# Vision tower on eight cores: tiles 0 and 1 run half a stage ahead of tiles 2 and 3, the row scale comes from the variance, VectorE adds the value bias

## The chip, the cores and the metric

The kernel runs on the eight cores of one Trainium2 chip. Each core computes 8 of the 64 images and holds all weights; no data passes between cores. The metric is the device time of one execution, in microseconds (us), of the slowest core. The five engines of a core are TensorE (PE in the profile; its weight loads are PEld), VectorE (DVE), ScalarE (ACT), GpSimd (POOL) and SyncE (SP), which here only issues transfers. Each works through its own instructions in order, and they wait for each other through semaphores.

## The reference

A small vision transformer in float32. In words, with `LN` for a layer norm without gain:

```python
h = patches(x) @ W + b + pos                       # 36 patches and a class token: 37 rows an image, 192 wide
h = h + attention(LN(h))                           # 12 heads of 64, biases on q, k, v and out, causal softmax
h = h + bitlinear_ffn(LN(h))                       # 8-bit rows, ternary weights, see below
h = h + rope_attention(LN(h))                      # 12 heads of 16, weights erf(score) + 1 in place of exp, causal
x = LN(h)                                          # a second stream
x = x + attention(LN(x) * g1 + b1)                 # 12 heads of 16, full softmax
x = x + moe(LN(x) * g2 + b2)                       # router, top 2 of 8 experts of 768, gelu
out = h + x

def bitlinear(x, w, g):
    x_norm = x * rsqrt(mean(x * x) + 1e-6) * g
    scale = 127 / max(max(abs(x_norm)), 1e-5)      # one scale a row
    x_q = clip(round(x_norm * scale), -128, 127) / scale
    w_q = clip(round(w / mean(abs(w))), -1, 1) * mean(abs(w))
    return x_q @ w_q.T
# ffn: up, gate = split(bitlinear(x, w_in, g_in)); bitlinear(silu(gate) * up, w_out, g_out)
```

The kernel keeps both streams, `h` and `x1`.

## The kernel before

**Tiles.** The 8 images of a core are 4 tiles of 2 images, 74 rows each. A tile has rows on partitions; for a projection it is transposed by TensorE and copied out by ScalarE into `xf`, in which tiles 0 and 1 are half 0 and tiles 2 and 3 half 1. Tile i owns the accumulator banks 2i and 2i+1.

**Stages.** Patch embedding; attention 0; the quantised feed-forward layer; attention 1 (rotary, erf); attention 2; router; then the eight experts, 48 blocks of 128 hidden columns over all 296 rows. Before the experts everything is done tile by tile or half by half.

**What sets the order.** A table `ORDER` (line 50) holds for each engine a list of steps, such as `oproj0.2`: the output projection of attention 0 for tile 2. Each engine issues its steps in exactly that order, and an instruction that waits holds everything behind it on its engine. A step named `qk0.1` runs queries and keys of half 0 (the function `odd` maps tiles 1 and 3 to halves 0 and 1).

**The steps that the prediction speaks of.**
- Attention 0: `queries_keys0` (TensorE L524 and L525, 24 matmuls of 148 columns a half), copied out as QT by ScalarE (L872) and as KT by VectorE (L1155); scores (L571, L575); VectorE subtracts the row maximum (L1172, L1178), ScalarE takes exp (L889), TensorE transposes (L600), ScalarE copies to Pt (L894). Values: TensorE L528 and L529, ScalarE copies to V (L882), GpSimd adds the bias (L397). Weighted sum L612, normalised by VectorE (L1205, L1210), transposed (L619), output projection L628, residual L1218, mean and variance L1113 and L1115.
- Ternary weights: ScalarE sums magnitudes (`quant_sum`, L856) and scales (`quant_scaled`, L862), VectorE rounds and clips (`quant_round`, L1196, L1200).
- Feed-forward rows: VectorE applies the layer norm to y (L1119), GpSimd multiplies by g_in (L424), ScalarE sums squares (L931), GpSimd forms the root (L411, L414), VectorE takes the maximum and scales (L1232 to L1247), ScalarE rounds (L936), VectorE L1258 makes the integer rows. Hidden rows: gate and product (L950, L1266), GpSimd multiplies by g_out (L430), and again root, maximum, rounding (L962, L1277), `down` (L662), residual L1282.
- Attention 1 and 2: transposes of the normed rows L514, projections L524 to L529, scores L717 and L741, weighted sums L680 (24 matmuls of 17 columns for a pair of tiles appear as 48 records), output transposes L688, output projections L695, causal weights L1316.
- Experts: ScalarE rounds weights to the high part (L985, L988), GpSimd forms the low part (L447, L452, L453); experts 0 and 1 are prepared during attention 1 and 2. Router logits L756, transposes of the residual L817, first expert matmuls L782.

Weights arrive through SyncE's queue in the order patches, w1 in five parts, the ternary layer's w_in and w_out, wo1, rotary tables, w3, router tables, experts.

## Time and profile before

| | us |
|---|---|
| median of 3 runs (lowest, highest) | 262.86 (262.24, 263.07) |
| the profiled execution | 262.23 |
| its span, first to last instruction, core 6 | 260.4 |
| spans of the eight cores | 256.8 to 260.4 |

| engine | busy us | share |
|---|---|---|
| TensorE | 223.9 | 86% |
| VectorE | 155.1 | 60% |
| ScalarE | 125.9 | 48% |
| GpSimd | 114.3 | 44% |

The profile is of one execution on core 6. All later times are counted from the start of its span.
### The profile page before, as it was taken

To read this page: it belongs to the slowest core of one execution; us is meant where nothing else is said; L and a number is where in the kernel's file an instruction comes from. 1 tells how busy PE (TensorE), PEld (TensorE's weight loads), DVE (VectorE), ACT (ScalarE), POOL (GpSimd) and SP (SyncE) were. 2 spreads that over 40 slices of the span, in tenths; PEclk is the share of its full clock that TensorE was granted. 3 is DMA by queue.
4 is the path that set the end of the run, shared out by engine and by line. 5 is a ranking of instruction groups with operands and counts; after the bars stand their busy time and mean duration, and the time that the engine had idled before them with its cause. 6 is when DMAs were issued, how large, how long until landed. Compare 5 with 4: busy or idle time off the path is not lost.

```text
span 260.4 us, 4548 instructions; the slowest of 8 cores (256.8 to 260.4 us)
## 1 busy us (share of the span) xinstructions
PE 223.9 (86%) x1690; PEld 197.6 (76%) x1690; DVE 155.1 (60%) x369; ACT 125.9 (48%) x279; POOL 114.3 (44%) x157
## 2 busy tenths in 40 slices
PE   0967899899984669898889999949979999999994
PEld 0847758659961368696778999938979999999993
DVE  0043160129888845753964381596277899997574
ACT  1001137457159541913024992105766887685551
POOL 4175008050278621490540063161696888983000
PEclk9997799999999559999679995575879999999999
DMA  6999599500000000005000004100034442400001
GB/s 141 213 240 309 112 264 279 225 1 3 4 3 0 0 0 3 1 0 213 1 0 3 0 3 173 41 1 0 3 102 148 176 178 86 161 1 1 3 0 35
DMA packets 6677, 20.35 MB, mean 78 GB/s; under 512 B 1320, under 2 KB 3048, under 8 KB 6336
## 3 DMA queue, kind: packets, MB, share of 16 engines
q1 hardware_dynamic: 5840, 18.64, 22.8%
q0 software_dynamic: 384, 0.84, 2.0%
q10 hardware_dynamic: 432, 0.59, 0.9%
q8 instruction: 13, 0.21, 0.4%
q14 instruction: 8, 0.07, 0.1%
HBM read 19.84 MB, written 0.23 MB: 77 GB/s over the span
## 4 chain that ended last, share of the span: by engine, by line
PE 72%; DVE 11%; DMA 7%; ACT 3%; SPq 2%; issue 2%; POOL 1%; DVEq 0%; ACTq 0%; POOLq 0%
PE ps L782 13%; DMA w<-in_w_dram 7%; PE ps L524 6%; PE ps L680 6%; PE ps L525 5%; PE ps L791 3%; PE ps L528 3%; PE ps L529 3%; PE ps L796 3%; PE ps L792 3%; PE ps L795 3%; PE ps L793 3%; PE ps L612 3%; PE ps L741 2%; PE ps L717 2%; PE ps L600 2%
## 5 line engine op out<-in xcount | busy, mean ns | idle before, releaser
L1425 DVE TENSOR_TENSOR gl<-graw,gh 128x296 fp32r<-128x296 f32 x48 | 39.4, 821 | 9.6 <-ACT gh L1079 8.6
L447 POOL TENSOR_TENSOR e1l<-est,e1h 128x768 fp32r<-128x768 f32 x16 | 30.2, 1907 | 24.0 <-ACT e1h L985 23.9
L782 PE MATMUL ps<-xT,e1h 128*128 128x296 f32 x144 | 36.5, 318 | 0.0
L524 PE MATMUL ps<-xf,w 128*128 128x148 f32 x108 | 26.2, 328 | 4.2 <-DMA w<-in_w_dram 2.0
L1073 ACT ACTIVATE graw<-ps 128x296 f32<-128x296 f32 x48 | 20.1, 419 | 18.8 <-PE ps L782 18.7
L782 PE MATMUL ps<-xT,e1l 128*128 128x296 f32 x96 | 28.9, 311 | 0.0
L782 PEld LDWEIGHTS ps<-xT,e1h 128*128 128x128 f32 x144 | 26.7, 205 | 0.2 <-issue 0.2
L525 PE MATMUL ps<-xf,w 128*128 128x148 f32 x108 | 25.6, 324 | 0.0
L524 PEld LDWEIGHTS ps<-xf,w 128*128 128x128 f32 x108 | 20.0, 221 | 5.2 <-ACT xf L846 2.6
L379 POOL TENSOR_TENSOR vare<-mv,eps_ln 74x1 f32<-74x1 f32 x24 | 5.5, 229 | 40.6 <-DVE mv L1115 40.3
L1418 DVE TENSOR_TENSOR graw<-graw,ps 128x296 f32<-128x296 f32 x48 | 21.6, 452 | 2.7 <-PE ps L808 2.7
L1079 ACT CAST gh<-graw 128x296 fp32r<-128x296 f32 x48 | 20.9, 435 | 3.0 <-DVE graw L1418 2.1
L525 PEld LDWEIGHTS ps<-xf,w 128*128 128x128 f32 x108 | 20.0, 220 | 0.0
L782 PEld LDWEIGHTS ps<-xT,e1l 128*128 128x128 f32 x96 | 19.5, 203 | 0.0
L1172 DVE TENSOR_REDUCE peak<-ps 74x12 f32<-74x888 f32 x8 | 8.6, 1075 | 18.0 <-PE ps L575 9.9
L680 PEld LDWEIGHTS ps<-V,Pt 74*74 74x74 f32 x192 | 17.6, 184 | 2.0 <-DVE Pt L1316 1.9
L680 PE MATMUL ps<-V,Pt 74*74 74x17 f32 x192 | 17.8, 243 | 1.5 <-DVE Pt L1316 1.5
L397 POOL TENSOR_TENSOR V<-V,bv_t 74x768 f32<-74x768 f32 x4 | 6.7, 1679 | 26.1 <-ACT V L882 26.1
L453 POOL TENSOR_TENSOR e<-est,e 128x384 fp32r<-128x384 f32 x16 | 17.2, 1076 | 0.0
L791 PE MATMUL ps<-gh,e 128*128 128x296 f32 x48 | 15.6, 325 | 1.4 <-DVE gl L1425 1.4
L504 PE MATMUL ps<-wtok,xp 128*74 128x192 f32 x48 | 9.9, 376 | 6.4 <-DMA xp<-in_x_dram 6.4
L796 PE MATMUL ps<-gl,e 128*128 128x296 f32 x48 | 14.6, 304 | 0.0
(194 smaller groups left out, 533.9 us busy)
## 6 DMA issues: line engine op xcount, KB each, us to landing
est<-in_moe_dram SPq DMA_DIRECT2D x8, 768.0 KB, 4.7
est<-in_moe_dram SPq DMA_DIRECT2D x8, 576.0 KB, 5.7
...
```

Source lines behind the costliest of these rows:

```text
L447: nc.gpsimd.tensor_tensor(e1l[:, c, :], raw, e1h[:, c, :].bitcast(F32), ALU.subtract).then_inc(W["el"], 1)
L453: nc.gpsimd.tensor_tensor(e2[:, k, D + K1:2 * D], raw[:, :, 0:K0], e2[:, k, 0:K0].bitcast(F32), ALU.subtract).then_inc(W["el"], 1)
L524: nc.tensor.matmul(ps[:, bank, a:a + HALF], w[:, 0, c:c + 128], xf[:, 0, at], start=True, stop=False)
L525: return nc.tensor.matmul(ps[:, bank, a:a + HALF], w[:, 1, c:c + 128], xf[:, 1, at], start=False, stop=True)
L680: mm = nc.tensor.matmul(ps[0:R, 2 * i, n * (HE + 1):(n + 1) * (HE + 1)], Pt1[:, i, n * R:(n + 1) * R], V1[:, i, n, :], start=True, stop=True)
L782: mm = nc.tensor.matmul(ps[:, j % 4, 0:N], wt, xT[:, k, :], start=(n == 0), stop=(n == 4))
L791: nc.tensor.matmul(ps[:, 4, 0:N], w2[:, k, 0:K0], high, start=first, stop=False)
L796: mm = nc.tensor.matmul(ps[:, 5, 0:N], w2[:, k, K0:D + K1], low, start=False, stop=last)
L1073: nc.scalar.activation(graw[:, j % RING, :], ps[:, j % 4, 0:N], ACT.Gelu).then_inc(X["gelu"], 1)
L1079: nc.scalar.copy(gh[:, j % 3, :], graw[:, j % RING, :]).then_inc(X["gh"], 1)
L1418: nc.vector.tensor_tensor(graw[:, j % RING, :], graw[:, j % RING, :], ps[:, 6 + j // FM % 2, 0:N], ALU.mult).then_inc(X["gate"], 1)
L1425: nc.vector.tensor_tensor(gl[:, j % 3, :], graw[:, j % RING, :], gh[:, j % 3, :].bitcast(F32), ALU.subtract).then_inc(X["gl"], 1)
```

## The change

All names below are steps of the table. The computation is the same but for rounding.

1. **The order.** Tiles 0 and 1 go through each stage ahead of tiles 2 and 3 by about half a stage, from attention 0 to the router. Projections run by half as before; what stands between them is new. Experts 0 and 1 are prepared earlier (`high0`, `low0` in attention 0; `high1`, `low1` in attention 1). ScalarE sums the magnitudes of the ternary weights before it copies QT, and VectorE rounds these weights before it normalises tile 0. The values of attention 0 are projected before the scores of tile 0.
2. **The row scale of the quantised layer.** The layer norm's output has mean 0 and a variance that follows from the variance v of its input: 1/sqrt(mean(y*y) + 1e-6) times the norm's factor is 1/sqrt(v*(1 + 1e-6) + 1e-11). VectorE forms v*(1+1e-6) + 1e-11 (one value a row), GpSimd takes the power -0.5, VectorE computes (h - mean) * g_in in one instruction. GpSimd's addition and power for the norm, VectorE's L1119, GpSimd's L424 and ScalarE's sum of squares L931 go for this layer.
3. **Elementwise work moved to VectorE.** The product with g_out (L430 of GpSimd) and the value bias: VectorE reads the values from the accumulator, adds the bias and writes V, in place of ScalarE's L882 and GpSimd's L397.

```diff
@@ ORDER, tensor (two of its lines)
-        qk0.1 scores0.01 turn0.0 qk0.3 turn0.1 quant.0 scores0.23 weight0.01 turn0.23 oturn0.0 weight0.2 oproj0.0 oturn0.1
+        qk0.0 turn1.23 val0.01 scores0.0 qk0.1 scores0.1 turn0.0 val0.2 quant.0 turn0.1 val0.3 weight0.01 scores0.23
...
@@ pool
-            def values_bias(i):
-                pool.wait_ge(A0["vo"], i + 1)
-                if i == 0:
-                    pool.wait_ge(IN["bias"], 32)
-                nc.gpsimd.tensor_tensor(V[:, i, :, 0:HD], V[:, i, :, 0:HD],
-                                        bv_t[:, :].rearrange("p (n e) -> p n e", n=NH), ALU.add).then_inc(A0["vb"], 1)
...
-            def root(k, i):
...
+            def root_rows(i):
+                pool.wait_ge(F["var1"], i + 1)
+                nc.gpsimd.tensor_tensor(rms[0][:, i:i + 1], rq[0][:, i:i + 1], halfneg[:, :], ALU.pow).then_inc(F["rms1"], 1)
+
+            def root_hidden(i):
+                pool.wait_ge(F["ss2"], i + 1)
+                nc.gpsimd.tensor_tensor(rq[1][:, i:i + 1], ss[1][:, i:i + 1], eps_rms[:, :], ALU.add
...
-            def rows_gain(i):
...
-                nc.gpsimd.tensor_tensor(xn[:, i % 2, :], y[:, i, 0:D], g_in[:, :], ALU.mult).then_inc(F["xn"], 1)
-
-            def hidden_gain(i):
...
-                nc.gpsimd.tensor_tensor(zn[:, i % 2, :], z[:, i % 2, :], g_out[:, :], ALU.mult).then_inc(F["zn"], 1)
...
@@ tensor
             def weighted0(i):
                 pe.wait_ge(A0["pt"], 2 * i + 2)
-                pe.wait_ge(A0["vb"], i + 1)
+                pe.wait_ge(A0["vo"], i + 1)
...
@@ scalar
-            def values_out0(i):
-                b = 4 + 2 * (i % 2)
-                act.wait_ge(A0["v"], i + 1)
-                nc.scalar.copy(V[:, i, :, 0:HD].rearrange("p (b n) e -> p b n e", b=2),
-                               ps[0:R, b:b + 2, 0:VH].rearrange("p b (n e) -> p b n e", n=6)).then_inc(A0["vo"], 1)
...
-            def rows_act(i):
...
-                nc.scalar.activation(t1[:, i % 2, :], y[:, i, 0:D], ACT.Square, scale=float(D) ** -0.5,
-                                     accum_out=ss[0][:, i:i + 1]).then_inc(F["ss1"], 1)
...
@@ vector, end of residual0
                 ln_stats(L2, i, h)
-
-            def at_turn0(i):
...
+                dve.wait_ge(*after(L2, "mv", i))
+                nc.vector.tensor_scalar(rq[0][:, i:i + 1], mv[:, i, 1:2], 1.0 + EPS_RMS, EPS_LN * EPS_RMS, ALU.mult, ALU.add
+                                        ).then_inc(F["var1"], 1)
+
+            def values_out0(i):
+                b = 4 + 2 * (i % 2)
+                dve.wait_ge(A0["v"], i + 1)
...
+                nc.vector.tensor_tensor(V[:, i, :, 0:HD].rearrange("p (b n) e -> p b n e", b=2),
+                                        ps[0:R, b:b + 2, 0:VH].rearrange("p b (n e) -> p b n e", n=6),
+                                        bv_t[:, :].rearrange("p (b n e) -> p b n e", b=2, n=6), ALU.add).then_inc(A0["vo"], 1)
...
-            def rows_scaled(i):
+            def rows_centred(i):
...
+                nc.vector.scalar_tensor_tensor(xn[:, i % 2, :], h[:, i, :], mv[:, i, 0:1], g_in[:, :], ALU.subtract, ALU.mult
+                                               ).then_inc(F["xn"], 1)
                 dve.wait_ge(F["xn"], i + 1)
                 largest(0, i, xn[:, i % 2, :])
...
             def hidden_scaled(i):
+                dve.wait_ge(F["z"], i + 1)
+                if i >= 2:
+                    dve.wait_ge(F["t2"], i - 1)
+                nc.vector.tensor_tensor(zn[:, i % 2, :], z[:, i % 2, :], g_out[:, :], ALU.mult).then_inc(F["zn"], 1)
                 dve.wait_ge(F["zn"], i + 1)
                 largest(1, i, zn[:, i % 2, :])
```

Three places of the new order. First ScalarE at the start of attention 0, before: queries of half 0 go to QT right behind the first copies, and the magnitudes of the ternary weights (wq_in, wq_out) come behind exp and V.

```order
L846 COPY xf<-ps 128x2x74 x2
L872 ACTIVATE QT<-ps,bqk 128x148 x6
L846 COPY xf<-ps 128x2x74 x2
L889 ACTIVATE prob<-prob 74x444 x2
L882 COPY V<-ps 74x12x64 x2
L856 ACTIVATE wq_in,wsum<-win_in 128x2048
L856 ACTIVATE wq_out,wsum<-wout_in 128x768
L889 ACTIVATE prob<-prob 74x444 x2
```

The same place of ScalarE now.

```order
L792 COPY xf<-ps 128x2x74 x4
L802 ACTIVATE wq_in,wsum<-win_in 128x2048
L802 ACTIVATE wq_out,wsum<-wout_in 128x768
L818 ACTIVATE QT<-ps,bqk 128x148 x6
L826 ACTIVATE prob<-prob 74x444 x2
L818 ACTIVATE QT<-ps,bqk 128x148 x6
```

The magnitudes stand ahead of QT, so QT and with it the scores of tile 0 wait for the transfers of win_in and wout_in. The copies of V are gone from ScalarE.

Then TensorE at the end of attention 1, before: Pt are the weights of attention 1, O its outputs, y the normed rows for attention 2; the pair of L524 rows is the start of attention 2's projections.

```order
L688 MATMUL ps<-ident,O_150 128x74 x4
L695 MATMUL ps<-proj,OT_151 74x192 x4
L680 MATMUL ps<-V_147,Pt_149 74x17 x24
L688 MATMUL ps<-ident,O_150 128x74 x2
L695 MATMUL ps<-proj,OT_151 74x192 x2
L688 MATMUL ps<-ident,O_150 128x74 x2
L695 MATMUL ps<-proj,OT_151 74x192 x2
L514 MATMUL ps<-ident,y 128x74 x4
L524 MATMUL ps<-xf,w_121 128x148
```

The same place of TensorE now, from the scores of tiles 2 and 3 on.

```order
L663 MATMUL ps<-Qz_143,KT_146 74x296
L473 MATMUL ps<-ident,y 128x74 x4
L483 MATMUL ps<-xf,w_121 128x148
...
L488 MATMUL ps<-w_121,xf 74x192
L626 MATMUL ps<-V_147,Pt_149 74x17 x24
L634 MATMUL ps<-ident,O_150 128x74 x2
L684 MATMUL ps<-key_cols,query_rows 74x444
```

Attention 2's projections of tiles 0 and 1 (L483 to L488) now stand ahead of attention 1's weighted sums of tiles 2 and 3 (L626), and attention 2's scores (L684) begin before attention 1's output projections of tiles 2 and 3.

Last VectorE in the feed-forward layer, before: from the gate product z of tile 1 to that of tile 2.

```order
L1266 SCALAR_TENSOR_TENSOR z<-ps,dscale_95,sg 74x512
L1232 TENSOR_REDUCE amax_88<-zn 74x1
L1240 TENSOR_SCALAR amaxc_90<-amax_88,rms_86 74x1
L1243 RECIPROCAL arec_92<-amaxc_90 74x1
L1244 TENSOR_SCALAR dscale_96<-amaxc_90,w_79 74x1
L1247 SCALAR_TENSOR_TENSOR qscale_94<-arec_92,rms_86 74x1
L1258 TENSOR_SCALAR q_113<-t_112 74x192
L1266 SCALAR_TENSOR_TENSOR z<-ps,dscale_95,sg 74x512
```

VectorE now, from the gate product of tile 0 on.

```order
L1181 SCALAR_TENSOR_TENSOR z<-ps,dscale_95,sg 74x512
L1188 TENSOR_TENSOR zn<-z,g_out 74x512
L1140 TENSOR_REDUCE amax_88<-zn 74x1
L1174 TENSOR_SCALAR q_113<-t_112 74x192
L1181 SCALAR_TENSOR_TENSOR z<-ps,dscale_95,sg 74x512
L1188 TENSOR_TENSOR zn<-z,g_out 74x512
L1140 TENSOR_REDUCE amax_88<-zn 74x1
```

A product with g_out (L1188) stands behind each gate product; it was GpSimd's.

## Rows read from the trace of the kernel before

**Rows 1.** Stretch table, core 6; columns as in its head.

```profile
core 6: us, PE busy (x) PEld busy (x) DVE busy (x) ACT busy (x) POOL busy (x), PEclk, DMA share, GB/s
31.20:61.30 30.10, 28.00 (x260) 20.15 (x259) 10.32 (x18) 16.91 (x32) 8.64 (x6) 1.00 0.58 170
61.30:94.60 33.30, 24.18 (x203) 18.31 (x201) 28.94 (x89) 20.11 (x49) 17.49 (x37) 0.86 0.00 1
94.60:117.40 22.80, 21.42 (x164) 19.91 (x165) 12.02 (x23) 8.41 (x14) 10.30 (x12) 0.91 0.00 1
117.40:133.90 16.50, 13.61 (x95) 10.83 (x93) 10.25 (x32) 3.10 (x8) 4.49 (x10) 0.79 0.24 84
133.90:157.00 23.10, 22.63 (x255) 21.79 (x255) 12.83 (x26) 16.96 (x33) 7.70 (x11) 1.00 0.00 1
157.00:170.70 13.70, 13.70 (x89) 12.65 (x89) 6.16 (x23) 2.39 (x7) 2.96 (x6) 0.50 0.29 102
170.70:178.90 8.20, 3.95 (x30) 3.21 (x28) 6.73 (x22) 1.23 (x6) 4.04 (x8) 0.70 0.00 0
178.90:256.50 77.60, 76.17 (x508) 72.68 (x508) 59.57 (x115) 53.59 (x125) 45.87 (x37) 0.94 0.20 72
```

**Rows 2.** Stretch table of the feed-forward layer's end and what follows.

```profile
85.40:98.50 13.10, 9.05 (x48) 7.06 (x47) 7.98 (x29) 6.25 (x14) 5.12 (x11) 0.50 0.00 0
```

**Rows 3.** The issue of wout_in and its landing; columns: duration ns, start us.

```profile
L332 SPq DMA_DIRECT2D wout_in<-in_wout_dram x1: 741/741/741, 16.9 to 16.9; - x1
...
DMA to landing us min/median/max: 17.0/17.0/17.0
```

**Rows 4.** Timeline of ScalarE, 30 to 45 us; start, duration, engine, line, tiles.

```profile
31.43 0.94 ACT L872 ACTIVATE QT<-ps,bqk 128x148 f32<-128x148 f32 x3 [5.97 <-PE ps L525]
...
41.55 1.91 ACT L856 ACTIVATE wq_in<-win_in 128x2048 bf16<-128x2048 f32 x1
...
44.19 0.19 ACT L856 ACTIVATION_READ_ACCUMULATOR wq_out<-wout_in 128x1 f32 x1
```

**Rows 5.** Timeline of VectorE: first normalisation, start of the ternary rounding, what follows it.

```profile
61.30 0.22 DVE L1205 RECIPROCAL rden<-ps 74x12 f32<-74x12 f32 x1
...
63.55 1.21 DVE L1196 TENSOR_SCALAR win_in<-win_in 128x2048 f32<-128x2048 f32 x1
...
66.88 0.22 DVE L1205 RECIPROCAL rden<-ps 74x12 f32<-74x12 f32 x1
```

**Rows 6.** Timeline of TensorE, starts that mark the stages.

```profile
32.42 0.63 PE L571 MATMUL ps<-key_cols,query_rows 71*74 71x444 f32 x2 [0.77 <-ACT QT L872]
...
35.44 0.87 PE L528 MATMUL ps<-w,xf 128*74 128x384 f32 x2
...
40.66 0.94 PE L600 MATMUL ps<-ident,prob 74*74 74x74 f32 x12
...
94.63 0.86 PE L524 MATMUL ps<-xf,w 128*128 128x148 f32 x2
...
114.24 3.31 PE L680 MATMUL ps<-V,Pt 74*74 74x17 f32 x48
...
133.91 0.52 PE L524 MATMUL ps<-xf,w 128*128 128x148 f32 x2 [0.43 <-ACT xf L846]
```

**Rows 7.** Groups of GpSimd and VectorE; count, busy us, mean ns, idle before.

```profile
L430 POOL TENSOR_TENSOR zn<-z,g_out 74x512 f32<-74x512 f32 x4 | 5.0, 1262 | 2.4 <-DVE z L1266 2.3
L1129 DVE SCALAR_TENSOR_TENSOR y<-x,mv,gains 74x192 f32<-74x192 f32 x8 | 3.6, 448 | 0.1
```

**Rows 8.** Timeline of TensorE: the last weighted sum, in the stretch at half clock.

```profile
163.76 3.15 PE L680 MATMUL ps<-V,Pt 74*74 74x17 f32 x24
```

**Rows 9.** Timeline of VectorE and GpSimd, 169 to 175 us.

```profile
169.71 0.61 DVE L1129 SCALAR_TENSOR_TENSOR y<-x,mv,gains 74x192 f32<-74x192 f32 x2
...
173.74 2.52 POOL L460 TENSOR_TENSOR hx<-h,x 74x192 f32<-74x192 f32 x4
173.86 1.27 DVE L1129 SCALAR_TENSOR_TENSOR y<-x,mv,gains 74x192 f32<-74x192 f32 x2
```

206 lines of the change are left out of this document (74 added, 132 removed).

## The prediction

> **What bounds the kernel now.** I read the stretch table first. From 178.9 us to 256.5 us the experts run; TensorE is busy for 76.17 of 77.6 us, and the change touches nothing there [rows 1]. So the question is only when the router's last logits are out, 178.9 us before. Between 31.2 and 178.9 us the same table shows four kinds of limit. Up to 61.3 us and again from 94.6 to 117.4 us and from 133.9 to 157.0 us TensorE is nearly full (28.00 of 30.10, 21.42 of 22.80, 22.63 of 23.10). In the feed-forward layer (61.3 to 94.6) VectorE is, 28.94 of 33.30, and TensorE has 9.1 us without work. From 117.4 to 133.9 neither is full: the path goes around through norms of single tiles. From 157.0 to 170.7 TensorE is busy all the time, but at a granted clock of 0.50, its lower level of 1.2 GHz. Idle TensorE over the seven stretches is 147.7 - 127.5 = 20.2 us. That, and the half clock, is all that a new order can win.
>
> The chain of waits confirms it: it stays on TensorE but for the feed-forward layer and the two places with norms. The timeline of TensorE then gives marks to count from [rows 6]: scores of tile 0 at 32.42, projections of attention 1 at 94.63, the first weighted sums of attention 1 at 114.24, projections of attention 2 at 133.91.
>
> **The start: ScalarE waits for the ternary weights.** The magnitudes now stand ahead of QT. wout_in is issued at 16.9 and lands 17.0 later, at 33.9 [rows 3]. The magnitudes take from 41.55 to 44.38, 2.8 us, and QT twice 0.94 [rows 4]. So QT is complete at 33.9 + 2.8 + 1.9 = 38.6, and the scores of tile 0 start there and not at 32.42: 6.2 us late. Cover is the value projection of tiles 0 and 1, moved ahead, 35.44 to 40.66 = 5.2 us [rows 6]; it can start near 32.2 and ends at 37.4. TensorE loses 1.2 us more than before. From there the work is before's in another order: the projections of half 1 cover softmax of tile 0. The scaled ternary weights come at 56 us, since ScalarE is free for them as soon as tile 1's Pt is copied, and their rounding (63.55 to 66.88, 3.3 us [rows 5]) fits before the first normalisation. I get that normalisation at 59.5 and not at 61.3: -1.8 us. If the router's small tables land after 49 us, ScalarE stands behind them and this is lost; transfers had drained by then in every core I looked at.
>
> **The value bias.** ScalarE loses 4 copies and GpSimd 4 additions, VectorE gains 4 reads of 768 columns from the accumulator (its nearest row, 448 ns for 192 columns [rows 7], scaled gives 1.8 us at most; I take 1), at a time when it is busy for 10.32 of 30.10 us [rows 1]. I cost it at nothing; GpSimd's addition and its hop leave the path to the weighted sum, which does not wait for it either. Between -0.5 and +1 us.
>
> **The feed-forward layer.** VectorE bounds it, so its list is what counts. The ternary rounding is out of the stretch: -3.3. In come the products with g_out. GpSimd needs 1262 ns for one [rows 7]; VectorE's nearest is 448 ns for 192 columns with two operands of SBUF [rows 7], so 512 columns lie between 0.45 and 448 x 512 / 192 = 1.2 us; I take 0.65, near the lower one, since a fixed part of the 448 does not grow with the columns. Only two of them lie before the mark: +1.3. Row scale: the norm's application goes, one product of the same kind comes, and a one-value instruction of 0.2 us a tile: +0.8. Two softmax passes of tiles 2 and 3 come in, and the end of the hidden rows of tiles 2 and 3 goes behind the mark; I take the two as equal, to 2 us either way. The 4.4 us in which VectorE stood still (33.3 - 28.9) were waits for a root or a rounding of a tile; with other tiles between I keep 3.5, and lose 1 to GpSimd (next part). So 33.3 - 3.3 + 1.3 + 0.8 - 0.9 + 1.0 = 32.2 from the first normalisation; projections of attention 1 start at 59.5 + 32.2 = 91.7, and with a copy of ScalarE standing in the way at 92.2: -2.4 us against 94.63. TensorE is idle for more of that time than before, so it starts them at half clock as before [rows 2].
>
> What hangs over this part is GpSimd. It now prepares expert 0 here, six instructions of 0.6 to 1.9 us, and the trace has a place where GpSimd adds two rows of SBUF while VectorE multiplies two: the pair of VectorE takes 1.27 us, and 0.61 alone [rows 9]. The Trainium skill ("SBUF — State Buffer", section "SBUF: two separate sides") calls the port that the two share an exclusive lock, which a VectorE instruction with two SBUF inputs needs against a GpSimd instruction that reads SBUF; by that rule, the trace agrees, 1.27 against 0.61. By the rule each collision could cost as much as the GpSimd instruction; by the row 0.66 a pair. The 1.0 in the sum goes by the row.
>
> **Attention 1.** From the projections to the end of the weighted sums of tiles 0 and 1 and the projections of half 1 the set of TensorE's steps is the same; before it took 94.6 to 117.4, 22.8 us, nearly full [rows 1]. New in it: the hidden chain of tiles 2 and 3 is still on VectorE beside it, so TensorE waits about 1.6 us for the masked weights and for the last rows; and the weighted sums, small matmuls, now stand with gaps around them. In before, such a stretch ended in half clock (117.4 to 133.9 shows 0.79 with 13.61 busy). Half the cost of one such drop over the projections of half 1 is 1.7. So 92.2 + 22.8 + 1.6 + 1.7 = 118.3: +0.9 against 117.4.
>
> **Attention 1 to 2: the gain.** Before, all four tiles' outputs and norms lay between 117.4 and 133.9. Now tiles 0 and 1 need two output projections (1.9 us), then VectorE's residual, norm, second norm and gain for two tiles (5 us), both beside the scores of tiles 2 and 3: I take 7.0. Projections of attention 2 start at 125.3 and not at 133.91: -8.6. Still open behind them are the weighted sums and output projections of tiles 2 and 3; a pair of weighted sums is 3.3 us (114.24 [rows 6]), with the outputs 5.1. Net -3.5.
>
> **The end.** Before, 133.9 to 178.9 took 45.0 us. All of its TensorE work stays. From 170.7 on TensorE is idle for 4.25 of 8.20 us, since the norms of tiles 2 and 3 end together on VectorE, where the second pair takes 1.27 us beside GpSimd [rows 1, 9]; with tile 2 done earlier only tile 3 is left: -0.8. The half clock from 157.0 to 170.7, where a weighted sum takes 3.15 us and not 1.65 [rows 6, 8], I expect again: transposes and weighted sums still stand in a row there.
>
> **Sum.** -3.5 - 0.8 = -4.3 us for the last logits: 174.6 and not 178.9. Experts unchanged. The profiled execution took 262.23, of which its span is 260.4; it becomes 257.9. The median of the runs shown is 0.6 above the profiled one, 262.86, so I predict 258.5.
>
> **Rivals.**
> - *The clock stays up.* TensorE has fewer gaps after 118 us. If the stretch like 157.0 to 170.7 ran at 1.00, its 13.7 us would lose some 6. For: the gaps before it shrink. Against: in before it fell at 157.0 after 23 us in which TensorE was 98% busy, so gaps were not the cause there, small matmuls were. 252.5 us.
> - *The order buys idle time and pays it in clock.* Two more drops, one over each half-1 projection and one weighted-sum pair behind it, at about 2 us each beyond what I count. For: the new order alternates small matmuls with waits in both attentions. Against: large projections follow at once. 262.5 us. The Trainium skill ("TensorE: Matmul & The Clock Gate", section "HAM oscillation — how this bites in real kernels") says that gaps between bursts of matmuls send the clock down again; by that rule this rival would hold, and the trace agrees at 117.4 to 133.9, with 13.61 busy of 16.50 and a clock of 0.79 [rows 1].
> - *Slower: GpSimd holds VectorE.* Place: the feed-forward layer and attention 1, where VectorE is the bound and GpSimd forms the low parts of experts 0 and 1, 14 us in all. Price: up to 1.9 us for each two-operand instruction of VectorE that meets one. From four such meetings on, with the 1.2 us lost at the start, the gain of 4.3 is gone; at six it is +2. 264.5 us. Against: root and maximum instructions have one operand, and half of the low parts fall beside reads of the accumulator.
> - *The change does not do what it says:* tile 3 ends as late as before since VectorE, in order, serves tiles 0 and 1 first. Then the end does not move, and this falls together with 262.5.
>
> **How the numbers follow.** Chances: forecast 0.48, clock stays up 0.20, paid in clock (or no lead) 0.20, slower 0.12. This kernel's runs differ by 0.3%, 0.8 us, so a change under that can't be told from none. Faster by more: the first two and 0.08 of the third, 0.76; within: 0.12; slower: 0.12. The forecast's own range is 255.5 to 260.5 (the feed-forward bounds of 2 us and the bias). The 8 in 10 range reaches down to the clock case and up to the third: 252.5 to 263.5.
>
> **What would show it.** Scores of tile 0 start near 38.6 behind a wait of ScalarE for the ternary weights; first normalisation near 59.5; projections of attention 1 near 92.2, those of attention 2 near 125.3 with weighted sums behind them; last logits near 174.6, the experts' 77.6 us unchanged. VectorE instructions with two SBUF operands near their lone durations. The forecast is wrong if the projections of attention 2 start after 129, if the experts' stretch changes by over 1 us, or if the clock table shows no half-clock stretch near the end.

## The result: 2.3% slower, where the forecast said 1.7% faster

The changed kernel takes 269.25 us, median of four runs (267.78 to 272.55), beside 262.58 us (262.24 to 263.07) for the kernel before, run with it. The ratio is 1.0234, 95% interval 1.0182 to 1.0285. The forecast was 258.5 us in a range of 252.5 to 263.5, so it was wrong in sign. All ratios and spans here leave out the executions in which a die has a lower clock, or whose time is over 1.5% above the fastest of the same kernel, which is why the plain median of a kernel can lie well above what its ratio says.

The profiled execution took 268.8 us, its slowest core 267.0. The page of that core (busy time and share of the span by engine; then two rows of its slices, the second the granted clock of TensorE in tenths):

```profile
span 267.0 us, 4523 instructions; the slowest of 8 cores (262.3 to 267.0 us)
...
PE 227.5 (85%) x1690; PEld 200.0 (75%) x1690; DVE 168.4 (63%) x381; ACT 122.2 (46%) x267; POOL 98.3 (37%) x133
...
PE   2969859999785588819889999994989999999994
...
PEclk9988968999979559956999858965599999999999
...
PE 61%; DVE 18%; DMA 7%; SPq 5%; ACT 3%; issue 3%; POOL 2%; DVEq 0%; ACTq 0%
```

The stretch table. Its first stretch begins at the first projection. Its bounds 59.5, 95.3, 135.2 and 187.8 are the events that stand in [rows 1] at 61.3, 94.6, 133.9 and 178.9; 119.8 is where the projections of half 1 begin. In [rows 1] the last stretch ends with the experts' last matmul, in the last row but one here with the last instruction, so the last row gives the stretch to the experts' last matmul again:

```profile
core 6: us, PE busy (x) PEld busy (x) DVE busy (x) ACT busy (x) POOL busy (x), PEclk, DMA share, GB/s
17.70:59.50 41.80, 37.29 (x281) 29.45 (x282) 16.74 (x32) 14.69 (x30) 5.50 (x10) 0.88 0.61 183
59.50:95.30 35.80, 26.96 (x224) 20.40 (x220) 30.26 (x91) 20.22 (x42) 12.89 (x20) 0.84 0.12 40
95.30:119.80 24.50, 17.06 (x129) 15.31 (x130) 18.27 (x29) 9.49 (x16) 10.86 (x14) 0.78 0.01 2
119.80:135.20 15.40, 13.73 (x76) 11.74 (x76) 9.43 (x24) 3.31 (x7) 4.38 (x9) 0.85 0.24 90
135.20:157.70 22.50, 21.76 (x222) 20.40 (x222) 12.90 (x34) 9.25 (x20) 3.24 (x8) 0.87 0.01 1
157.70:187.80 30.10, 25.74 (x208) 23.29 (x209) 15.86 (x46) 9.71 (x26) 5.27 (x12) 0.73 0.00 1
187.80:267.00 79.20, 74.60 (x508) 70.97 (x507) 61.54 (x118) 53.70 (x126) 46.90 (x37) 0.97 0.21 74
187.80:263.11 75.31, 74.59 (x508) 70.97 (x507) 60.19 (x115) 53.30 (x125) 46.90 (x37) 0.97 0.21 74
```

Read it against the marks of the forecast. First normalisation 59.5 (59.5 forecast). Projections of attention 1 at 95.3 (92.2). Projections of half 1 start at 120.0 and end at 128.2 (118.3 forecast for their end). Projections of attention 2 at 135.2 (125.3). Last logits near 187.8 (174.6). The experts took 75.3 us to their last matmul, and 77.60 before [rows 1], where the granted clock was 0.94 and not 0.97: they were not unchanged.

The third row is the one to stop at: TensorE is busy for 17.06 of 24.50 us, where in before it was nearly full from the projections of half 0 to the end of those of half 1. The waits of the whole span say who it waited for (engine and line, what it waited for, total us, times, longest):

```profile
PE ps L473 <- DVE y L1023: 9.3, 4, 5.5
```

Four waits of transposes for normalised rows come to 9.3 us in the whole span; the longest, 5.5 us, is the one in this stretch. VectorE's and GpSimd's timelines there (start, duration, engine, line, what is written and read):

```profile
107.39 0.38 DVE L1023 TENSOR_SCALAR y<-h,mv,rstd 74x192 f32<-74x192 f32 x1 [0.93 <-POOL rstd L381]
...
112.23 3.56 POOL L427 TENSOR_TENSOR e1l<-est,e1h 128x768 fp32r<-128x768 f32 x2
112.30 6.61 DVE L1023 TENSOR_SCALAR y<-h,mv,rstd 74x192 f32<-74x192 f32 x1 [0.71 <-POOL rstd L381]
115.76 0.58 POOL L432 TENSOR_TENSOR e<-est,e 128x192 fp32r<-128x192 f32 x1
116.30 0.99 POOL L433 TENSOR_TENSOR e<-est,e 128x384 fp32r<-128x384 f32 x1
117.25 0.58 POOL L432 TENSOR_TENSOR e<-est,e 128x192 fp32r<-128x192 f32 x1
117.80 0.98 POOL L433 TENSOR_TENSOR e<-est,e 128x384 fp32r<-128x384 f32 x1
```

The same instruction took 0.38 us for tile 2 and 6.61 us for tile 3. It ended at 118.91, when GpSimd's series of six instructions for expert 1 ended (118.78). GpSimd is quiet beside the first of the two (its next instruction is at 110.70). On the seven other cores it took 3.68 to 3.69 us and ended behind the first two instructions of the series, which take 3.56.

**All cores, not one.** The eight cores of a kernel start their first projection at different times and fall into half clock at different places, so one core is a poor ruler. From here on each number for a stretch is the median over the eight cores of the profiled execution, read from TensorE's and VectorE's timelines of each. A is the first projection of attention 1, B that of its half 1, C that of attention 2. "Span" is the median span of the cores over all the executions that the ratios use.

| kernel | first norm. at | norm. to A | A to B | B to C | C to last logits | last logits at | span |
|---|---|---|---|---|---|---|---|
| before | 58.2 | 33.4 | 13.6 | 25.9 | 47.1 | 178.2 | 258.3 |
| changed | 59.6 | 36.2 | 21.5 | 14.8 | 52.7 | 184.8 | 263.9 |
| forecast (core 6) | 59.5 | 32.7 | 33.1 for A to C | | 49.3 | 174.6 | |

Against before, the changed kernel loses 1.4 us to the first normalisation, 2.8 in the feed-forward layer, wins 3.2 in attention 1 (36.3 for 39.5) and loses 5.6 behind C, where it does more: the sum, 6.6, is the difference of the last logits. The 1.4 is the least certain of them: the first normalisation lies between 56.5 and 61.3 us on the cores before and between 57.7 and 61.2 on those of the changed kernel, and counted from each core's first projection the two medians are 40.2 and 40.3. From the last logits to the experts' last matmul the median is 76.5 us before and 75.3 now, so 1.2 us come back there, and the spans differ by 5.6.

Half clock is not what grew behind the first normalisation. From there to the last logits, twice the missing share of the clock times the length of each stretch gives 39 us at the lower level on core 6 before [rows 1], and 49 us here. But core 6 was one of the two cores with the least of it before; the medians over the eight cores are 46 and 47 us. From the first projection to the first normalisation they are 3 and 7 us.

### The profile page after: what moved, and what is told of

The parts are those of the page before. It is cut to its first block, busy times and chain, and to the rows that moved or that the text cites. A ratio compares the mean times of both kernels' runs of the same rounds, so it can differ in the third digit from the quotient of the medians.

```text
span 267.0 us, 4523 instructions; the slowest of 8 cores (262.3 to 267.0 us)
## 1 busy us (share of the span) xinstructions
PE 227.5 (85%) x1690; PEld 200.0 (75%) x1690; DVE 168.4 (63%) x381; ACT 122.2 (46%) x267; POOL 98.3 (37%) x133
## 4 chain that ended last, share of the span: by engine, by line
PE 61%; DVE 18%; DMA 7%; SPq 5%; ACT 3%; issue 3%; POOL 2%; DVEq 0%; ACTq 0%
PE ps L728 13%; DMA wout_in<-in_wout_dram 7%; PE ps L483 6%; PE ps L484 5%; PE ps L626 4%; PE ps L737 3%; PE ps L574 3%; DVE y L1023 3%; PE ps L738 2%; PE ps L742 2%; PE ps L739 2%; PE ps L741 2%; SPq L328 2%; PE ps L488 2%; PE ps L487 2%
## 5 line engine op out<-in xcount | busy, mean ns | idle before, releaser
L1345 DVE TENSOR_TENSOR gl<-graw,gh 128x296 fp32r<-128x296 f32 x48 | 40.3, 840 | 7.1 <-ACT gh L983 6.0
L728 PE MATMUL ps<-xT,e1h 128*128 128x296 f32 x144 | 35.6, 312 | 0.0
L483 PE MATMUL ps<-xf,w 128*128 128x148 f32 x108 | 29.4, 362 | 2.2 <-ACT xf L792 1.4
L484 PE MATMUL ps<-xf,w 128*128 128x148 f32 x108 | 28.1, 350 | 0.0
L728 PEld LDWEIGHTS ps<-xT,e1h 128*128 128x128 f32 x144 | 25.9, 199 | 0.2 <-issue 0.2
L483 PEld LDWEIGHTS ps<-xf,w 128*128 128x128 f32 x108 | 22.9, 251 | 3.3 <-ACT xf L792 2.3
L484 PEld LDWEIGHTS ps<-xf,w 128*128 128x128 f32 x108 | 22.5, 246 | 0.0
L792 ACT COPY xf<-ps 128x148 f32<-128x148 f32 x12 | 3.2, 281 | 38.0 <-PE ps L473 38.0
L626 PE MATMUL ps<-V,Pt 74*74 74x17 f32 x192 | 16.8, 237 | 1.4 <-ACT Pt L831 0.9
L626 PEld LDWEIGHTS ps<-V,Pt 74*74 74x74 f32 x192 | 16.4, 174 | 2.0 <-ACT Pt L831 1.2
L473 PE MATMUL ps<-ident,y 74*128 74x74 f32 x32 | 5.9, 287 | 11.7 <-DVE y L1023 9.3
L826 ACT ACTIVATE prob<-prob 74x444 f32<-74x444 f32 x16 | 8.7, 572 | 13.5 <-DVE prob L1082 13.5
L902 ACT CAST e1h<-est 128x768 fp32r<-128x768 f32 x16 | 13.2, 835 | 3.7 <-DVE wq_out L1104 3.5
```

Of the source, the lines that this page charges most:

```text
L483: nc.tensor.matmul(ps[:, bank, a:a + HALF], w[:, 0, c:c + 128], xf[:, 0, at], start=True, stop=False)
L484: return nc.tensor.matmul(ps[:, bank, a:a + HALF], w[:, 1, c:c + 128], xf[:, 1, at], start=False, stop=True)
L626: mm = nc.tensor.matmul(ps[0:R, 2 * i, n * (HE + 1):(n + 1) * (HE + 1)], Pt1[:, i, n * R:(n + 1) * R], V1[:, i, n, :], start=True, stop=True)
L728: mm = nc.tensor.matmul(ps[:, j % 4, 0:N], wt, xT[:, k, :], start=(n == 0), stop=(n == 4))
L902: nc.scalar.copy(e1h[:, c, :], raw1[:, c * FF:(c + 1) * FF]).then_inc(W["eh"], 1)
L1345: nc.vector.tensor_tensor(gl[:, j % 3, :], graw[:, j % RING, :], gh[:, j % 3, :].bitcast(F32), ALU.subtract).then_inc(X["gl"], 1)
```

## The experiments

Sixteen kernels ran, each with the kernel before beside it on the same chip. Two questions came first: is the 6.61 us a wait for GpSimd, and does the late start cost?

**GpSimd's series behind the norm.** ScalarE's rounding of expert 1, on which the series waits, goes behind the copy of tile 3's turned rows:

```
- erf1.1 turn3_out.2 high1.0123 turn3_out.3
+ erf1.1 turn3_out.2 turn3_out.3 high1.0123
```

> The changed kernel, but ScalarE rounds the four parts of expert 1 behind the copy of tile 3's turned rows and not ahead of it, so GpSimd's six instructions for that expert cannot begin before VectorE has normalised tile 3's rows. Theory A (the port): that one VectorE instruction, 6.61 us on the slowest core and 3.69 on the seven others, stands in the changed kernel because GpSimd's series runs back to back beside it; here it takes 0.37 again, the projections of half 1 start 3 to 6 us earlier, and the time is 263 to 265 us (269.25 for the changed kernel). Theory B: the time is lost to something else and the next wait takes it up (half clock, the output of the projections): 268 to 269.5 us with a short instruction. Theory C: the series now meets other VectorE instructions or holds up the sum of the keys on GpSimd: the instruction is short, the time 265.5 to 268.

Measured: the instruction takes 0.37 to 0.38 us on all eight cores, A to B falls from 21.5 to 18.6, the span from 263.9 to 261.1 us. Only one time can be compared, 263.67 us, so there is no interval; the stretches carry the verdict. Theory A holds, at 2.9 us.

**The form of the instruction.** In the changed kernel, the same norm written with two tensor operands:

```
- nc.vector.tensor_scalar(dst, src, mv, rstd, ALU.subtract, ALU.mult)
+ nc.vector.scalar_tensor_tensor(dst, src, mv, rstd.to_broadcast([R, D]), ALU.subtract, ALU.mult)
```

> The changed kernel, its norm ahead of attention 1 written as an instruction with two tensor operands in SBUF (rows, and the root spread over the columns) in place of one operand and two values of a row. Everything else stands as in the changed kernel, GpSimd's series beside tile 3's norm too. Theory A (any VectorE instruction that needs what the two share waits until the series has a gap): it takes 3.3 to 3.7 us on most cores again and 6.2 to 6.6 on a few. Theory B (only the form with one operand is held for the whole series; a form with two is held by single instructions, as the 1.01 us of the row product shows): 0.4 to 2.2 us, and the time falls 2 to 3 us.

Measured: 3.79 us on seven cores and 6.70 on one, 0.41 where GpSimd is quiet; ratio 1.031 (1.025 to 1.037). Theory A, each time 0.1 us above its range: the form does not matter, the series does.

**Queries ahead of the magnitudes.**

```
- turn1_out.23 magnitude.0 qk0_out.0 exp0.0
+ turn1_out.23 qk0_out.0 magnitude.0 exp0.0
```

> The changed kernel, but ScalarE copies the queries of half 0 ahead of the magnitudes of the ternary weights, so it does not wait for their transfer with QT behind it. Theory A (the start lost time): scores of tile 0 begin without the 3.15 us of waiting and at full clock; the first normalisation comes 2 to 4 us earlier after the first projections than in the changed kernel (41.8 us there), and the time is 265.5 to 267.5 us. Theory B: ternary weights then come later and VectorE or the feed-forward layer waits for them, so nothing is won: 268.5 to 270 us.

Measured: ratio 1.0014 (0.9962 to 1.0065), span 258.5 us. The first normalisation is at 56.1 and not 59.6, or 37.1 us behind the first projection and not 40.3, as theory A said. The time fell by more than theory A asked for. The profiled execution shows 3.8 us at the last logits and the median of its cores is 260.1 us; where the other 1.6 us of the median span are won no trace shows. The rows show the start. In the changed kernel ScalarE waits for the transfer of wout_in, then takes QT; TensorE waits 3.15 us for it and then runs at half clock until 42.5 (24 matmuls of scores in 1.80 us, and projections in pairs at 0.70):

```profile
31.58 1.91 ACT L802 ACTIVATE wq_in<-win_in 128x2048 bf16<-128x2048 f32 x1 [4.33 <-DMA wout_in<-in_wout_dram]
...
34.31 1.73 ACT L818 ACTIVATE QT<-ps,bqk 128x148 f32<-128x148 f32 x6
...
36.10 1.02 PE L527 MATMUL ps<-key_cols,query_rows 71*74 71x444 f32 x2 [3.15 <-ACT QT L818]
37.05 1.80 PE L531 MATMUL ps<-KT,QT 64*74 64x74 f32 x24
38.78 0.86 PE L483 MATMUL ps<-xf,w 128*128 128x148 f32 x2
39.43 0.70 PE L484 MATMUL ps<-xf,w 128*128 128x148 f32 x2
```

With QT first (core 0 of that kernel) there is no wait and no half clock at this place, and the magnitudes wait for their transfer with nobody behind them:

```profile
27.54 1.77 ACT L818 ACTIVATE QT<-ps,bqk 128x148 f32<-128x148 f32 x6
30.91 1.91 ACT L802 ACTIVATE wq_in<-win_in 128x2048 bf16<-128x2048 f32 x1 [1.59 <-DMA wout_in<-in_wout_dram]
...
33.49 1.02 PE L531 MATMUL ps<-KT,QT 64*74 64x74 f32 x24
34.45 0.52 PE L483 MATMUL ps<-xf,w 128*128 128x148 f32 x2
```

**Both at once.**

> The changed kernel with both mends at once: queries of half 0 copied ahead of the magnitudes, and GpSimd's series for expert 1 behind tile 3's norm. Alone, the first took the middle of the cores' spans from 263.9 us to about 258.8, the second to about 261.0. Theory A (two separate losses): the gains add, middle of the cores' spans near 256, time 258.5 to 260.5 us, so the order itself does win 2 to 4 us against the kernel before. Theory B: both fill the same wait before the projections of half 1, or the clock takes one of them back: time 261.5 to 263.5 us.

Measured: ratio 0.9944 (0.9907 to 0.9981), span 255.6 us, first normalisation 55.0, A to B 18.7. The gains add. The order is now faster than before, but A still comes 35.9 us behind the first normalisation, and not 32.7.

**The arithmetic alone.** The changed functions with the old kernel's order of tiles:

```
- qk0.0 turn1.23 val0.01 scores0.0 qk0.1 scores0.1 turn0.0 val0.2 quant.0 ...
+ qk0.0 turn1.23 scores0.01 val0.01 turn0.0 qk0.1 turn0.1 quant.0 val0.23 ...
```

> Parts two and three of the change alone: row scale from the variance, product with g_out and value bias on VectorE, but the order of tiles and of expert parts as in the kernel before. Theory A (only the order loses): the shorter way from residual to row scale wins 1 to 3 us in the feed-forward layer against the kernel before, 260 to 262 us. Theory B (the arithmetic loses, since VectorE bounds the layer and gets four products of 0.69 us more): 264 to 266 us, and most of the loss of the changed kernel is not its order.

Then the same with the products with g_out back on GpSimd:

```
+ def hidden_gain(i): ... nc.gpsimd.tensor_tensor(zn, z, g_out, ALU.mult)
- nc.vector.tensor_tensor(zn, z, g_out, ALU.mult)
```

> The old order with the new row scale and value bias, but the products with g_out back on GpSimd. With them on VectorE the stretch from the first normalisation to the projections of attention 1 took 35.6 us, against 33.3 in the kernel before. Theory A (the four products of 0.69 us on the engine that bounds the layer are the loss): the stretch falls to 31.5 to 33 us and the time to 260.5 to 262 us. Theory B (the loss lies in the new way to the row scale, or in the root that now follows the variance): the stretch stays at 35 us or more, the time at 263.5 to 265.

And the kernel before with the value bias on VectorE and nothing else changed:

> The kernel before with one part of the change: value bias and copy out of the accumulator in one VectorE instruction a tile, none on ScalarE and GpSimd. Theory A: ScalarE, which stands behind the magnitudes and four copies, is freed, and the first normalisation comes 1 to 1.5 us earlier after the first projections; 261 to 262 us. Theory B: VectorE gets four instructions of about 1 us between its softmax work and what TensorE waits for, so nothing or 0.5 us is lost; 262.5 to 263.5 us.

Measured: arithmetic alone 1.0096 (1.0048 to 1.0144) with 35.6 us from the first normalisation to A; with the products back on GpSimd 1.0000 (0.9963 to 1.0036) and 33.2; value bias alone 1.0014 (0.998 to 1.0048) and 33.3. So the value bias and the new row scale together are worth nothing that an interval of 0.4% shows, and in the old order the four products cost VectorE 2.4 us. Of the first of these theory A fell: the shorter way wins nothing, and the time is theory B's, though at 1.0 of 2.3% the arithmetic is less than the "most of the loss" that theory B claimed. Theory A of the second held. Of the bias theory B held: nothing is won, with 58.8 and not 58.2 for the first normalisation, within the spread of the cores.

**The same products in the new order.** With both mends, products on GpSimd:

```
- low0.3 root1.2 root2.01 root1.3 rstd3.01 root2.23
+ low0.3 root1.2 gated.0 root2.0 gated.1 root2.1 root1.3 rstd3.01 gated.2 root2.2 gated.3 root2.3
```

> The changed kernel with both mends, and besides with the products with g_out on GpSimd, the hidden maxima a little later in VectorE's list. Theory A (VectorE bounds the layer in the new order too): 2 to 3 us less than with both mends alone, the stretch from the first normalisation to the projections of attention 1 near 33 us. Theory B (tiles 0 and 1 alone have no other tile's work that covers GpSimd's 1.26 us and the low parts of expert 0): no gain or 1 to 2 us more.

Measured: ratio 1.0089 (1.0055 to 1.0124), 36.7 us to A where both mends alone have 35.9. Theory B: in the new order the products belong on VectorE, in the old one on GpSimd. The maxima of tiles 0 and 1 also stand later in VectorE's list here, and that part was not tried by itself.

**What makes the feed-forward layer long.** Four tries on it. Tile 1's rows turned earlier, on the changed kernel:

```
- turn3.0 rturn.3 up.3 turn3.1 proj1.0
+ turn3.0 rturn.3 turn3.1 up.3 proj1.0
```

> The changed kernel, but TensorE turns tile 1's rows for attention 1 ahead of tile 3's product with the first ternary weights, and ScalarE copies them ahead of tile 3's gate. In the changed kernel VectorE had these rows at 92.5 us and ScalarE's copy came at 95.0. Theory A: the first projections of attention 1 start 0.7 to 2 us earlier and the time falls by as much, 267.3 to 268.6 us. Theory B: the gate of tile 3 comes later by as much, VectorE's hidden rows of tiles 2 and 3 are late for attention 1, nothing is won: 269 to 270 us.

Tile 0's product with the ternary weights ahead of tile 2's output projection, on both mends:

```
- rturn.0 oproj0.2 up.0 rturn.1
+ rturn.0 up.0 oproj0.2 rturn.1
```

> The changed kernel with both mends, and TensorE does tile 0's product with the first ternary weights ahead of tile 2's output projection of attention 0, VectorE tile 0's gate and hidden product ahead of tile 2's residual. In the kernel with both mends VectorE stood 3.55 us still before that residual, while TensorE did the output projection at half clock. Theory A (the wait in VectorE's list is the part of the feed-forward layer that I had not counted): the stretch from the first normalisation to the projections of attention 1 falls from 36.4 to 34 to 35 us and the time by 1 to 2 us. Theory B: tiles 2 and 3 then come later by as much and hold attention 1: no gain.

Both series of GpSimd out of the layer, on both mends:

```
- bias.01 low0.01 root1.0 low0.2 root1.1 low0.3 root1.2 ... low1.0123 keys1.1 rstd4.01 ... rstd5.23
+ bias.01 root1.0 root1.1 root1.2 ... keys1.1 rstd4.01 ... rstd5.23 low0.0123 low1.0123
```

> The changed kernel with both mends, and GpSimd forms the low parts of experts 0 and 1 only in attention 2, behind its last roots for that layer. Nothing of GpSimd's is then beside the feed-forward layer and the projections of half 1 but roots and the sum of the keys. Theory A (GpSimd holds VectorE here too, by single instructions): the product of tile 1's rows takes 0.41 us and not 1.01, the one-value instruction behind it 0.16 and not 0.69, and the sum of the keys of half 1 comes 1 us earlier: 1 to 2 us less than with both mends (261.45 us, fast runs 0.994 of the kernel before). Theory B (these fall into waits of the layer, and transfers of experts 2 and 3 now come late): no change within 0.5 us, or more.

Measured: the earlier turn 1.017 (1.006 to 1.028), span 263.4, which cannot be told from the changed kernel; the earlier product 1.018 (1.013 to 1.023) with 37.6 us to A, so it loses; the series late 1.0223 (1.0144 to 1.0301), span 260.8. The last is the run that taught most, since it is slow in a new place and fast in the old one: 33.2 us to A and not 35.9, but 59.8 from C to the last logits and not 52.7.

First the layer. VectorE and TensorE of the changed kernel (core 6):

```profile
66.15 0.34 DVE L1122 TENSOR_TENSOR h<-ps,h 74x192 f32<-74x192 f32 x1
...
68.57 0.99 POOL L433 TENSOR_TENSOR e<-est,e 128x384 fp32r<-128x384 f32 x1
...
68.96 1.01 DVE L1165 SCALAR_TENSOR_TENSOR xn<-h,mv,g_in 74x192 f32<-74x192 f32 x1
...
70.59 0.98 POOL L433 TENSOR_TENSOR e<-est,e 128x384 fp32r<-128x384 f32 x1
...
70.90 0.69 DVE L1155 SCALAR_TENSOR_TENSOR qscale<-arec,rms 74x1 f32<-74x1 f32 x1
71.52 0.22 DVE L1109 RECIPROCAL rden<-ps 74x12 f32<-74x12 f32 x1
...
74.01 3.46 PE L574 MATMUL ps<-wo,OT 128*74 128x192 f32 x12 [0.24 <-ACT OT L845]
...
77.58 0.35 DVE L1122 TENSOR_TENSOR h<-ps,h 74x192 f32<-74x192 f32 x1 [2.88 <-PE ps L574]
```

and with GpSimd's series gone (core 7 of that kernel):

```profile
62.10 0.34 DVE L1122 TENSOR_TENSOR h<-ps,h 74x192 f32<-74x192 f32 x1
...
64.91 0.40 DVE L1165 SCALAR_TENSOR_TENSOR xn<-h,mv,g_in 74x192 f32<-74x192 f32 x1
...
66.24 0.15 DVE L1155 SCALAR_TENSOR_TENSOR qscale<-arec,rms 74x1 f32<-74x1 f32 x1
66.32 0.22 DVE L1109 RECIPROCAL rden<-ps 74x12 f32<-74x12 f32 x1
...
68.81 2.17 PE L574 MATMUL ps<-wo,OT 128*74 128x192 f32 x12 [0.31 <-ACT OT L845]
...
71.09 0.35 DVE L1122 TENSOR_TENSOR h<-ps,h 74x192 f32<-74x192 f32 x1 [1.59 <-PE ps L574]
...
141.06 4.25 DVE L1033 SCALAR_TENSOR_TENSOR y<-x,mv,gains 74x192 f32<-74x192 f32 x1
...
141.52 3.56 POOL L427 TENSOR_TENSOR e1l<-est,e1h 128x768 fp32r<-128x768 f32 x2
...
145.34 1.58 DVE L1038 SCALAR_TENSOR_TENSOR y<-y,rstd,gains 74x192 f32<-74x192 f32 x1
```

Beside GpSimd (its instruction at 68.57 ends at 69.56, the row product at 69.97) the row product takes 1.01 us and not 0.40, and a one-value instruction 0.69 and not 0.15: 1.15 us together. That is what my forecast had counted, 1.0. What it had not counted stands behind: tile 2's normalisation (71.52) is 1.15 us later, TensorE idles for 1.3 us before it turns this output and not for 0.1, is then at half clock, and needs 3.46 us for the output projection and not 2.17; VectorE waits 2.88 us for it and not 1.59. From residual to residual that is 11.43 us against 8.99. A hold of 1.15 us has become 2.4. The cores bear this out. In the changed kernel all eight need 35.8 or 36.6 us from the first normalisation to A; with the series gone six need 33.1 to 33.3 and two 34.9, and on these two the clock is at its lower level for about 4 us more. So the hold costs about 1 us and the drop of the clock behind it 1.7.

Then the last three rows. The series now meets tile 3's gain ahead of attention 2, and the pair that takes 0.41 us each elsewhere takes 4.25 and 1.58. It is the same hold at a third place, on all eight cores. Three of them need 55.3 us from C to the last logits, with 22 us at the lower clock level (23 in the changed kernel); the others need 59.0 to 60.7, with 33 to 37 us of it. On those, more than half of the loss is clock behind the hold.

**Both series in gaps.** Expert 0's behind tile 3's norm ahead of attention 1, expert 1's behind tile 3's gain ahead of attention 2, each with a wait for it, on both mends:

```
- bias.01 low0.01 root1.0 low0.2 root1.1 low0.3 root1.2 ... low1.0123 keys1.1 ... rstd5.23 rstd6.0123
+ bias.01 root1.0 root1.1 root1.2 ... low0.0123 keys1.1 ... rstd5.23 low1.0123 rstd6.0123
+ low0: if c == 0: pool.wait_ge(*after(L3, "y", T - 1))
+ low1: if c == 0: pool.wait_ge(*after(L5, "y", T - 1))
```

> The changed kernel with both mends, and GpSimd's two series stand where VectorE does not need both its operands from SBUF: expert 0's behind tile 3's norm ahead of attention 1, expert 1's behind tile 3's second norm ahead of attention 2, each behind a wait for that norm. Theory A (GpSimd's series were the loss in the feed-forward layer too): with the series late but unguarded this stretch, from the first normalisation to the projections of attention 1, had fallen from about 36.3 to 33.2 us, and then a norm of attention 2 stood 4.25 us. Here the first stays at 33.2 and the norm takes 0.41: middle of the cores' spans near 252.5 (255.6 with both mends), time 256 to 258 us. Theory B (the late transfers for experts 2 and 3, or GpSimd being late with the sums of the residual, take it back): 259 to 262 us.

Measured: ratio 0.9845 (0.9793 to 0.9898) from the two times 257.97 and 258.83 us, span 253.9, 33.3 us from the first normalisation to A, 52.7 from C to the logits. Two more of its five executions took 261.85 and 262.11 us; with them the mean is 260.2 us, 0.8% under before, and the median span 254.0. So the gain of this kernel in time is 0.8 to 1.5%. Theory A, with a span 1.4 us above what I had named. On core 5 the norm that had taken 4.25 us takes 0.41, and the series starts just behind the last gain:

```profile
142.88 0.41 DVE L1033 SCALAR_TENSOR_TENSOR y<-x,mv,gains 74x192 f32<-74x192 f32 x1
143.47 0.41 DVE L1038 SCALAR_TENSOR_TENSOR y<-y,rstd,gains 74x192 f32<-74x192 f32 x1 [0.18 <-POOL rstd L381]
...
143.96 3.57 POOL L427 TENSOR_TENSOR e1l<-est,e1h 128x768 fp32r<-128x768 f32 x2 [0.60 <-DVE y L1038]
```

What now sets the time is which cores lose the clock. From A to the last logits, core 2 and core 6 of the same execution (columns as in the stretch table):

```profile
86.20:177.17 90.97, 82.57 (x632) 74.96 (x632) 50.41 (x131) 31.61 (x67) 30.44 (x49) 0.76 0.09 31
86.90:170.75 83.85, 75.01 (x632) 67.41 (x632) 50.24 (x131) 31.62 (x67) 30.43 (x49) 0.85 0.10 34
```

VectorE and ScalarE do the same work in the same time; TensorE needs 7.6 us more for the same matmuls, at a clock of 0.76 and not 0.85. Two of the eight cores stand near 91 us, and the slowest core is the metric.

**Only this, on the changed kernel.**

> The changed kernel as it is, magnitudes ahead of QT too, with only GpSimd's two series moved as in the run before this one. Theory A (the series cost 3 us at tile 3's norm and 3 us in the feed-forward layer): middle of the cores' spans 257.5 to 258 (263.9 in the changed kernel, 258.3 in the kernel before), time 261 to 263 us, so the order would not have been slower than before with nothing else mended. Theory B (the late start had already used up what the series took): 263 to 266 us.

Measured: ratio 1.0053 (1.0013 to 1.0092), span 258.1, 34.1 us to A and 18.5 from A to B. By this ratio the series alone were 1.8 of the 2.3% by which the changed kernel is slower. The ratio rests on the faster half of twelve executions; all twelve (262.06 to 268.10 us, mean 265.6) are 1.3% above before, and then it is 1.0 of 2.3%. The span is near what theory A named (258.5 over all twelve), the time is theory B's: in the profiled execution three cores need 91 us from A to the last logits and the other five 84 to 86, and the slowest decides. Four cores need 34.9 us to A and four 33.1 to 33.3, so with the late start left in, half of the cores keep the drop of the clock in the feed-forward layer.

**Both series in one gap.**

> As the first of these, but both series, 14 us in one, behind tile 3's second norm ahead of attention 2, so that GpSimd is free for the sum of the keys of half 1. Theory A: the scores of tiles 2 and 3 come up to 1 us earlier and VectorE has 8 us without such work in attention 2, so 0 to 1 us less than the first. Theory B: the second series reaches tile 0's residual and last norm in attention 2 and holds one of them for up to 3 us: 1 to 3 us more.

Measured: ratio 1.0196 (1.0148 to 1.0245), 58.6 us from C to the logits. Worse than theory B, which had 1 to 3 us more for it, and in another way than I wrote: beside a pair of 1.43 us, VectorE waits for a root of GpSimd's, which in its queue stands behind the series:

```profile
153.50 1.43 DVE L1033 SCALAR_TENSOR_TENSOR y<-x,mv,gains 74x192 f32<-74x192 f32 x2
158.19 0.61 DVE L1038 SCALAR_TENSOR_TENSOR y<-y,rstd,gains 74x192 f32<-74x192 f32 x2 [3.26 <-POOL rstd L381]
```

**The rest of the copy ahead of A.** Series in gaps, and tile 1's rows turned ahead of tile 3's product:

> The first of these, with tile 1's rows turned ahead of tile 3's product with the ternary weights. Theory A: the projections of attention 1 wait for ScalarE's copy of these rows, 2.6 us behind VectorE, so they come 0.5 to 1 us earlier and so does the end. Theory B: as before without that mend, VectorE's hidden work of tile 3 is late by as much, 0 to 1 us more.

Measured: ratio 0.9861 (0.9809 to 0.9914), span 253.4; 32.5 us to A (33.3 without), A to B 17.7 (18.8). In the stretches theory A holds by 0.8 us; in the time the two cannot be told apart.

**The end.** On both mends, tile 3's output ahead of the logits of tiles 0 and 1:

```
- oproj2.2 logits.01 oturn2.3 oproj2.3 turn6.2
+ oproj2.2 oturn2.3 oproj2.3 logits.01 turn6.2
```

> The changed kernel with both mends, and at the end of attention 2 tile 3's output is turned and projected ahead of the logits of tiles 0 and 1 (on TensorE and ScalarE). In the changed kernel these eight small matmuls, 1.5 us at half clock, stood ahead of the last tile. Theory A (the last tile's chain sets the end): last logits 1 to 1.5 us earlier, the time by as much. Theory B (VectorE, which takes tile 2 first, sets it): under 0.5 us.

Measured: ratio 0.9993 (0.9951 to 1.0035), 52.9 us from C to the logits and not 52.7. Theory B, nothing won.

The two kernels with both mends and the series in gaps beat both kernels, by 1.5% and 1.4% against before by their ratios. The second rests on four of five executions (all five average 259.3 us, 1.2% under before), and is the firmer of the two.

## Why the prediction was wrong, step by step

| step | forecast | measured | what the runs show in its place |
|---|---|---|---|
| first normalisation | -1.8 | +1.4, or 0 from the first projection | waiting for the transfer cost TensorE 3.15 us and then half clock; QT first gives -3.5 |
| value bias | 0 | 0 | right |
| feed-forward layer, normalisation to A | -0.6 | +2.8 | GpSimd's series for expert 0, 2.1 to 2.9, of it about 1 hold and the rest clock; the copy ahead of A, 0.8 |
| A to C | -6.2 | -3.2 | GpSimd's series for expert 1, 2.9 on seven cores, 6.2 on one |
| C to last logits | +4.3 | +5.6 | ruler of one core; the 0.8 of the end did not come |
| experts | 0 | -1.2 | less time at the lower clock level (4 us, before 6); not forecast |

**The start.** The mechanism was named, but not its wait: the forecast had TensorE idle from 37.4 to 38.6, 1.2 us, and it was idle for 3.15 us. QT was complete at 36.0 and not at 38.6, but the values that were to cover the wait were through at 32.95 and not at 37.4. The step that failed is "TensorE loses 1.2 us more than before. From there the work is before's in another order": it took the cover of the value projections as the whole account. The idle time was followed by half clock until 42.5, in a stretch that before ran at 1.00 [rows 1], and the later work of VectorE, which I let come 1.8 us earlier than before, came no earlier (1.4 later by the median). That the mark of 59.5 was met on core 6 is chance: its first projection began 1.8 us earlier than in the trace before.

**The feed-forward layer.** The term that failed is "I keep 3.5, and lose 1 to GpSimd". The hold itself was 1.15 us. It was the wrong thing to stop at: the held instructions stood ahead of tile 2's normalisation, and so a round over TensorE at half clock was hung onto it. With the series away the median of the stretch is 33.2 to 33.3, and with the copy ahead of A mended as well 32.5, against my 32.7. So VectorE's own list was summed within 1 us (with no hold in it I would have said 31.7). That a copy stands "in the way" at 0.5 us was too little: on core 6 VectorE had tile 1's rows at 92.46 and A began at 95.3.

**Attention 1.** The term "1.6 us for the masked weights and for the last rows" missed the norm of tile 3, the very instruction that TensorE waited for. I had read the hold from a pair that took 1.27 us beside GpSimd and 0.61 alone [rows 9], and carried it as 0.66 a pair. That row shows one short meeting. It gives no upper bound for a series: 3.69 and 6.61 us for one instruction. The Trainium skill ("SBUF — State Buffer", section "SBUF: two separate sides") says that the one that starts first keeps the shared ports for its whole instruction and the other fully blocks. The trace agrees that it is a block and not a slower pace, but goes beyond one instruction: VectorE was not let in between the two instructions of 1.78 us, and on one core not between any of six. By the page's rule a hold would have cost 1.8 us at most, an estimate from the length of one of these GpSimd instructions.

**Attention 1 to 2** was right: 7.0 us from the end of the half-1 projections, 128.2, to C, 135.2. The whole step was only moved.

**Behind C.** I took 45.0 us for before from core 6. The eight cores have two values there, near 44.7 and near 47.1, and most have the second; the first goes with 18 us at the lower clock level, the second with 23. By the median the forecast for this stretch is 51.4 and the measured 52.7. The rest is the -0.8 of the end, which the kernel with tile 3's output ahead did not bring back either, and 0.5 that I cannot place. The clock is not it: the changed kernel has 23 us at the lower level there too. On core 6 the weighted sums of tiles 0 and 1 ran at half clock, 5.70 us for 48 matmuls against 3.47 before, but on the seven other cores they took 3.37.

**The experts.** "Experts unchanged" failed by its own mark of 1 us: 75.3 us to their last matmul on core 6 and not 77.6, by the median 75.3 and not 76.5. This was a gain, and no experiment was made on it.

**The rivals.** The slower one, that GpSimd holds VectorE in the feed-forward layer and attention 1, had 0.12 and was one of the two mechanisms, beside the start. I had priced it at "up to 1.9 us for each two-operand instruction" and asked for four to six meetings. In truth three meetings did it, one of 3.69 us. Its argument against ("half of the low parts fall beside reads of the accumulator") was of no use whatever the count, which was not made: the one that fell elsewhere met what everything waited for. The rival that pays in clock does not stand as a rival: 49 us at the lower level and not 39 is core 6, and the medians are 47 and 46. The Trainium skill ("TensorE: Matmul & The Clock Gate", section "HAM oscillation — how this bites in real kernels") says that gaps between bursts bring the clock down; the trace agrees in both places, since the clock is 0.50 from 36.0 to 42.5, behind the 3.15 us before the scores, and from 118.9 to 124.2, behind the 5.54 us before the half-1 projections. With the long wait gone the time at the lower level between A and B falls from 7.8 to 5.2 us by the median, so a part of the clock's loss is the tail of the waits and went with them, and a part stays without such a wait.
